# Layer-norm statistics of two key chunks on VectorE instead of TensorE and ScalarE, in an eight-core transformer layer

**Profile.** The page is one execution under the profiler, slowest core; times in us unless marked ns, Lnnn a source line. Parts: engine busy times, 40 slices in busy tenths (PEclk is TensorE's granted clock), DMA queues, the critical chain, the costliest instruction groups (busy, mean ns, idle before and its releaser), DMA issues.

```text
span 134.5 us, 4718 instructions; the slowest of 8 cores (132.1 to 134.5 us)
## 1 busy us (share of the span) xinstructions
PE 127.5 (95%) x1734; PEld 103.0 (77%) x1734; DVE 103.2 (77%) x325; ACT 81.4 (61%) x223; POOL 56.2 (42%) x125
## 2 busy tenths in 40 slices
...
GB/s 110 178 241 316 309 333 112 7 214 32 229 13 234 46 204 136 104 12 2 2 5 6 0 5 0 10 1 7 0 5 5 0 0 5 2 5 0 20 7 20
DMA packets 4614, 9.87 MB, mean 73 GB/s; under 512 B 1776, under 2 KB 2800, under 8 KB 4592
## 3 DMA queue, kind: packets, MB, share of 16 engines
...
...
## 4 chain that ended last, share of the span: by engine, by line
PE 82%; DMA 5%; POOL 5%; DVE 3%; issue 2%; ACT 1%; POOLq 0%; DVEq 0%
PE ring L738 55%; PE acc L738 14%; PE ring L748 4%; DMA maxima<-mturned 4%; PE ring L793 3%; PE ring L933 2%; POOL prek L544 2%; PE ring L977 2%; DMA qbd<-maxima 2%; POOL qbd L554 1%; ACT square L620 1%; POOL rstd L512 1%; DVE pmax L1085 1%; PE ring L845 1%; DVE hot L1161 1%
## 5 line engine op out<-in xcount | busy, mean ns | idle before, releaser
L647 ACT ACTIVATE prob<-ring 128x512 f32<-128x512 f32 (+3 forms) x96 | 39.3, 481 | 13.9 <-PE ring L738 13.4
L1085 DVE TENSOR_REDUCE pmax<-ring 128x1 f32<-128x512 f32 x48 | 31.6, 681 | 1.8 <-PE ring L738 1.6
L738 PE MATMUL ring<-qbd,kst 128*128 128x512 f32 (+2 forms) x96 | 29.6, 377 | 1.3 <-DMA qbd<-maxima 1.3
L738 PE MATMUL ring<-kst,qbd 128*128 128x512 f32 (+1 forms) x80 | 27.8, 401 | 0.4 <-issue 0.2
L566 POOL TENSOR_SCALAR_AFFINE_SELECT prob<-prob 128x64 f32<-128x64 f32 x64 | 15.8, 257 | 26.0 <-ACT prob L647 24.6
L738 PEld LDWEIGHTS ring<-qbd,kst 128*128 128x128 f32 x96 | 16.5, 189 | 4.9 <-DMA qbd<-maxima 1.7
L1082 DVE CUSTOM_DVE_ANT_0 masked<-ring,two 128x256 f32<-128x256 f32 (+1 forms) x32 | 17.4, 547 | 2.2 <-PE ring L738 2.1
L738 PEld LDWEIGHTS acc<-prob,vext 128*9 128x9 f32 x768 | 15.5, 91 | 3.2 <-issue 2.3
L738 PE MATMUL acc<-prob,vext 128*9 128x128 f32 (+7 forms) x768 | 17.9, 242 | 0.0
L738 PEld LDWEIGHTS ring<-kst,qbd 128*128 128x128 f32 x80 | 14.1, 188 | 4.3 <-issue 0.8
L594 POOL COPY loose_w<-ew 128x384 f32 x14 | 7.4, 552 | 11.8 <-PE ring L738 11.8
(11 more groups left out here) (169 smaller groups left out, 227.6 us busy)
## 6 DMA issues: line engine op xcount, KB each, us to landing
...
```

Source lines behind the costliest of these rows:

```text
L647: act.activation(prob[:, u % NPROB, :, col0(u):], scores[:, :, col0(u):], ACT.Exp, scale=SCALE).then_inc(read_sem("scores", u), 1)
L738: return nc.tensor.matmul(o, a, b, start=start, stop=stop, skip_group_check=True)
L1085: dve.tensor_reduce(found, bank("max", q)[:, 0:w], AX, ALU.max).then_inc(read_sem("max", q), 1)
```

**Timings so far.**

- time, median of 3 runs: 136.06 us (135.87 to 136.32)
- the profiled execution's own time: 136.6 us
- its span, slowest of 8 cores (132.1 to 134.5): 134.5 us
- PE matmul busy: 127.5 us, 95% of the span
- DVE (VectorE) busy: 103.2 us, 77%
- ACT (ScalarE) busy: 81.4 us, 61%
- POOL (GpSimd) busy: 56.2 us, 42%
- granted TensorE clock, mean of each core: 0.998 to 1.000
- DMA, whole span: 9.87 MB

**Task.**

```python
x = x + attention(layernorm(x), W_Q, W_K, W_V, W_O)      # 2048 tokens, D = 128, 16 heads of 8, rotary, causal
x = x + ffn(layernorm(x), router_w, router_bias, gate_w, up_w, down_w, sgate_w, sup_w, sdown_w)
def layernorm(x, eps=1e-5):
    m = mean(x); v = var(x)
    return (x - m) / sqrt(v + eps)
# ffn: softmax router, 4 of 32 experts of width 128, weights renormalised, silu(gate) * up, down; plus a shared expert of 512
```

**Patch.** Chunks 3 and 4 no longer go through `dev` and `squares`. Their tokens are loaded once more in natural layout (`xk`, two loads of 256 KB), and VectorE takes their statistics as it does for the queries. The order of the first loads is new, `xq` is loaded from the SyncE queue, and the spin ahead of `dev:1` is gone. The task lists of all engines are new. Some evacuations and copies have moved between engines, and some waits name another semaphore.

```diff
-SPIN = {("dev", 1): 10, ("K", 0): 2}
+SPIN = {("K", 0): 2}
+NATURAL = (3, 4)
-FIRST_LOADS = 4
+LOADS = (4, 0, 1, 0, 1, 2, 1, 0, 0)
 PE_ORDER = """
-center@6 dev:1@0 K:0@6 dev:2@1 K:1@2 K:2@0 dev:3@1 V:1@6 rows:0,0@2 rows:0,1@1 rows:0,2@3 rows:0,3@4 dev:4@5 rows:1,0@4 rows:1,1@0 rows:1,2@1
-rows:1,3@2 max:0@3 max:1@4 rows:2,0@0 max:2@1 rows:2,1@2 max:3@0 max:4@3 max:5@4 max:6@1 max:7@0 max:8@6 K:3@3 V:2@4 max:9@1 K:4@2 V:3@5 max:10@4
+dev:1@6 center@0 K:0@6 K:1@0 dev:2@1 V:1@6 K:2@2 rows:0,0@1 rows:0,1@3 V:2@0 rows:0,2@1 rows:0,3@3 rows:1,0@6 K:3@0 max:0@6 max:1@1 rows:1,1@2
+rows:1,2@3 rows:1,3@4 max:2@6 rows:2,0@2 rows:2,1@3 max:3@1 max:4@2 max:5@4 rows:2,2@6 max:6@1 max:7@3 max:8@5 max:9@2 K:4@0 V:3@6 max:10@1 V:4@4
...
 ACT_ORDER = """
-center dev:1 dev:2 hi:0 dev:3 hi:1 rows:0,0 rows:0,1 rows:0,2 rows:0,3 hi:2 rows:1,0 rows:1,1 rows:1,2 rows:1,3 rows:2,0 V:1 dev:4 rows:2,1 V:2 V:3
+dev:1 center hi:0 dev:2 hi:1 V:1 V:2 rows:0,2 rows:0,3 rows:1,0 hi:2 rows:1,1 rows:1,2 rows:1,3 rows:2,0 rows:2,1 rows:2,2 hi:3 V:3 V:4 rows:2,3
...
 DVE_ORDER = """
-stats:0 var:1 rope:0 sum:0 var:2 rope:1 sum:1 rope:2 sum:2 max:0 var:3 max:1 max:2 max:3 max:4 max:5 whole:0,0 max:6 whole:0,1 var:4 whole:0,2 mt:0
-rope:3 max:7 max:8 max:9 max:10 max:11 whole:1,0 whole:1,1 whole:1,2 mt:1 max:12 max:13 max:14 max:15 rope:4 max:16 max:17 max:18 whole:2,0 max:19
+stats:0 var:1 rope:0 sum:0 rope:1 sum:1 var:2 rows:0,0 rows:0,1 kstats:3 rope:2 sum:2 kstats:4 max:0 rope:3 max:1 max:2 max:3 max:4 max:5 whole:0,0
+max:6 whole:0,1 whole:0,2 mt:0 max:7 max:8 max:9 max:10 max:11 max:12 whole:1,0 whole:1,1 whole:1,2 mt:1 max:13 max:14 max:15 rope:4 max:16 max:17
...
 POOL_ORDER = """
-pad rstd:0 scale:0 rstd:1 scale:1 zero rstd:2 scale:2 lo:0 lo:1 queries:0 lo:2 queries:1 queries:2 rstd:3 scale:3 rstd:4 sum:3 lo:3 scale:4 causal:0
+pad rstd:0 scale:0 rstd:1 scale:1 lo:0 rstd:2 scale:2 lo:1 rstd:3 queries:0 scale:3 lo:2 queries:1 rstd:4 sum:3 lo:3 queries:2 scale:4 causal:0
...
+            load_turned(1)
             sp.dma_start(one[:, 0:O_WO], one_in[:, 0:O_WO]).then_inc(s["w_in"], 16)
-            load_turned(1)
+            sp.dma_start(xq[:], xq_in).then_inc(s["xq_in"], 16)
             load_turned(0)
-            load_turned(2)
             sp.dma_start(two[:, 0:T_MASK], two_in[:, 0:T_MASK]).then_inc(s["tab_in"], 16)
-            for n in range(3, NCH):
+            for n in range(2, NCH):
                 load_turned(n)
+            for k in range(len(NATURAL)):
+                sp.dma_start(xk[:, k * CT:(k + 1) * CT], xk_in[:, k * CT:(k + 1) * CT]).then_inc(xk_in_s[k], 16)
...
-            act.dma_start(xq[:], xq_in).then_inc(s["xq_in"], 16)
...
+            def keys_statistics(n):
+                i = NATURAL.index(n) * CT
+                dve.wait_ge(xk_in_s[NATURAL.index(n)], 16)
+                statistics(range(NA + i, NA + i + CT), [xk[:, i + t] for t in range(CT)], TILE0[n])
```

More of the change, by code:

```diff
@@ L135 @@
[L135 to L150, removed]
@@ new lines @@
+max:11@3 max:12@6 rows:2,3@2 rows:3,0@1 max:13@3 max:14@4 scores:0@6 scores:1@2 max:15@1 scores:2@5 scores:3@3 scores:4@6 scores:5@2 rows:3,1@4
+scores:6@1 scores:7@5 max:16@3 max:17@6 av:0 max:18@1 scores:8@2 scores:9@3 max:19@4 scores:10@6 scores:11@5 max:20@1 scores:12@0 scores:13@2
+scores:14@3 max:21@4 scores:15@6 max:22@1 max:23@5 av:1 max:24@4 max:25@0 rows:3,2@1 max:26@5 rows:3,3@2 max:27@3 max:28@4 max:29@1 out:0@0 rows:4,0@6
+av:2 av:3 scores:16@6 max:30@2 scores:17@3 max:31@4 scores:18@5 scores:19@0 max:32@6 max:33@1 scores:20@2 rows:4,1@3 max:34@4 scores:21@5 scores:22@0
@@ new lines @@
+scores:23@6 max:35@2 max:36@1 max:37@5 out:1@0 av:4 scores:24@6 max:38@1 scores:25@4 max:39@2 scores:26@3 av:5 max:40@6 scores:27@1 scores:28@4
+max:41@5 max:42@2 scores:29@3 rows:4,2@0 scores:30@6 out:2@1 scores:31@4 max:43@3 rows:4,3@5 max:44@6 max:45@2 max:46@0 max:47@4 av:6 av:7 scores:32@6
+max:48@1 out:3@5 scores:33@2 max:49@0 scores:34@3 scores:35@6 max:50@4 max:51@2 scores:36@1 aT:0@5 max:52@3 scores:37@0 max:53@6 y:0@5 scores:38@4
+scores:39@1 scores:40@2 max:54@5 scores:41@0 av:8 av:9 scores:42@4 max:55@6 scores:43@0 max:56@1 scores:44@5 max:57@2 x2T:0@3 scores:45@4 scores:46@6
@@ new lines @@
+max:58@0 scores:47@5 lg:0@3 scores:48@1 max:59@4 scores:49@6 max:60@2 scores:50@5 scores:51@1 max:61@0 scores:52@3 max:62@6 scores:53@4 scores:54@5
+max:63@2 max:64@1 scores:55@0 max:65@3 av:10 scores:56@6 scores:57@2 max:66@0 scores:58@1 scores:59@3 scores:60@4 max:67@6 sgate:0@5 scores:61@2
+scores:62@3 max:68@6 scores:63@0 max:69@1 max:70@4 max:71@2 rank:0@3 count:0@0 out:4@6 av:11 av:12 av:13 max:72@4 scores:64@0 scores:65@1 max:73@2
+max:74@3 scores:66@5 scores:67@4 sup:0@6 scores:68@2 max:75@3 before:0@5 scores:69@4 max:76@0 scores:70@1 max:77@6 scores:71@2 scores:72@5 rpT:0@3
@@ new lines @@
+gather:0,0@4 max:78@0 number:0@1 scores:73@3 max:79@6 part:6@2 scores:74@0 over:0@4 scores:75@3 scores:76@6 scores:77@5 gu:0,0@0 gu:0,1@1 av:14 av:15
+hT:0,0@6 scores:78@0 scores:79@1 scores:80@2 scores:81@3 gather:0,1@4 wT:0@5 scores:82@0 out:5@1 gather:0,2@2 scores:83@3 scores:84@4 scores:85@6
+scores:86@0 scores:87@5 hT:0,1@1 overw:0@3 av:16 scores:88@6 scores:89@2 scores:90@0 out:6@1 scores:91@3 scores:92@4 turned:0,0@5 scores:93@6
+scores:94@1 scores:95@2 av:17 gu:0,2@0 gu:0,3@6 av:18 av:19 gu:0,4@1 av:20 down:0,0@0 out:7@6 turned:0,1@2 hT:0,2@0 turned:0,2@3 aT:1@6 part:0@4
@@ new lines @@
+hT:0,3@5 y:1@6 down:0,1@0 down:0,2@2 gu:0,5@6 down:0,3@5 x2T:1@3 part:1@0 hT:0,4@1 lg:1@2 part:2@6 hT:0,5@3 down:0,4@1 sgate:1@4 count:1@0 rank:1@5
+part:3@6 sup:1@0 before:1@1 gather:1,0@5 rpT:1@2 gather:1,1@1 number:1@3 down:0,5@4 gu:1,0@5 gu:1,1@6 gu:1,2@3 gu:1,3@2 turned:1,0@6 hT:1,0@0 wT:1@1
+over:1@4 sdown part:4@6 overw:1@0 hT:1,1@1 turned:1,1@4 part:5@0 hT:1,2@3 gather:1,2@5 hT:1,3@6 down:1,0@1 down:1,1@0 gu:1,4@2 down:1,2@6 gu:1,5@1
+down:1,3@0 combine:0 combine:1 hT:1,4@2 turned:1,2@3 combine:2 hT:1,5@6 combine:3 down:1,4@0 down:1,5@6 combine:4 combine:5
@@ L160 @@
[L160 to L163, removed]
@@ L164 @@
-copy:1,4 tanh:1,2 copy:1,5 Y:1,0 wT:1 tanh:1,3 overw:1 gather:1,2 turned:1,1 tanh:1,4 Y:1,1 tanh:1,5 Y:1,2 Y:1,3 turned:1,2 Y:1,4 Y:1,5
+dev:1 center hi:0 dev:2 hi:1 V:1 V:2 rows:0,2 rows:0,3 rows:1,0 hi:2 rows:1,1 rows:1,2 rows:1,3 rows:2,0 rows:2,1 rows:2,2 hi:3 V:3 V:4 rows:2,3
+rows:3,0 exp:0 exp:1 exp:2 exp:3 exp:4 exp:5 exp:6 rows:3,1 exp:7 exp:8 exp:9 exp:10 exp:11 hi:4 exp:12 exp:13 exp:14 rows:3,2 sums:0 exp:15 rows:3,3
+rows:4,0 exp:16 sums:1 exp:17 exp:18 exp:19 exp:20 exp:21 exp:22 exp:23 rows:4,1 exp:24 exp:25 sums:2 exp:26 exp:27 exp:28 exp:29 exp:30 rows:4,2
@@ new lines @@
+exp:31 rows:4,3 sums:3 exp:32 exp:33 exp:34 exp:35 aT:0 exp:36 exp:37 exp:38 exp:39 exp:40 exp:41 exp:42 exp:43 exp:44 x2T:0 exp:45 exp:46 exp:47
+exp:48 exp:49 exp:50 exp:51 exp:52 exp:53 exp:54 x2h:0 exp:55 exp:56 exp:57 exp:58 exp:59 exp:60 sums:4 exp:61 exp:62 exp:63 stanh:0 route:0 exp:64
+exp:65 exp:66 exp:67 exp:68 exp:69 exp:70 rpT:0 exp:71 exp:72 gather:0,0 exp:73 exp:74 sums:5 exp:75 tanh:0,0 tanh:0,1 exp:76 exp:77 exp:78 exp:79
+exp:80 exp:81 exp:82 exp:83 exp:84 exp:85 exp:86 exp:87 sums:6 overw:0 exp:88 exp:89 exp:90 exp:91 exp:92 exp:93 exp:94 exp:95 tanh:0,2 tanh:0,3
@@ L165 @@
+sums:7 tanh:0,4 turned:0,1 hT:0,3 Y:0,1 turned:0,2 tanh:0,5 x2h:1 Y:0,2 x2T:1 hT:0,5 Y:0,3 route:1 stanh:1 gather:1,1 copy:1,1 tanh:1,0 tanh:1,1
+turned:1,0 wT:1 copy:1,3 tanh:1,2 copy:1,12 overw:1 tanh:1,3 copy:1,13 copy:1,14 hT:1,1 hT:1,3 tanh:1,4 Y:1,1 turned:1,1 Y:1,2 tanh:1,5 hT:1,4 hT:1,5
+Y:1,4 Y:1,5
 """
 DVE_ORDER = """
-stats:0 var:1 rope:0 sum:0 var:2 rope:1 sum:1 rope:2 sum:2 max:0 var:3 max:1 max:2 max:3 max:4 max:5 whole:0,0 max:6 whole:0,1 var:4 whole:0,2 mt:0
-rope:3 max:7 max:8 max:9 max:10 max:11 whole:1,0 whole:1,1 whole:1,2 mt:1 max:12 max:13 max:14 max:15 rope:4 max:16 max:17 max:18 whole:2,0 max:19
@@ L169 @@
[L169 to L176, removed]
@@ L177 @@
-hT:0,2 turned:0,0 inverse:6 out:6 hidden:0,3 inverse:7 out:7 Y:0,1 copy:0,5 gather:0,2 hT:0,3 y:1 add:0 stats2:1 turned:0,1 wT:0 norm2:1 half:0,4
-half:0,5 hidden:0,4 x2l:1 add:1 route:1,0 overw:0 route:1,1 route:1,2 route:1,3 route:1,4 Y:0,2 route:1,5 hidden:0,5 cover:1,0 cover:1,1 route:1,6
-rp:1 add:2 fixed:1,0 cover:1,2 hT:0,4 cover:1,3 Y:0,3 cover:1,4 route:1,7 route:1,8 route:1,9 turned:0,2 cover:1,5 Y:0,4 route:1,10 add:3 cover:1,6
-fixed:1,1 hidden:1,0 shidden:1 route:1,11 hT:0,5 route:1,12 route:1,13 hidden:1,1 number:1 copy:1,6 add:4 hT:1,0 loose:1 Y:0,5 hT:1,1 copy:1,7
@@ L181 @@
-hidden:1,2 hidden:1,3 copy:1,8 hT:1,2 copy:1,9 copy:1,10 copy:1,11 hT:1,3 add:5 hidden:1,4 hidden:1,5 hT:1,4 hT:1,5 end
+stats:0 var:1 rope:0 sum:0 rope:1 sum:1 var:2 rows:0,0 rows:0,1 kstats:3 rope:2 sum:2 kstats:4 max:0 rope:3 max:1 max:2 max:3 max:4 max:5 whole:0,0
+max:6 whole:0,1 whole:0,2 mt:0 max:7 max:8 max:9 max:10 max:11 max:12 whole:1,0 whole:1,1 whole:1,2 mt:1 max:13 max:14 max:15 rope:4 max:16 max:17
```

(112 more changed lines are left out.)

24 lines of the change are left out of this document (3 added, 21 removed).

**Predicted.** TensorE was taken to bound the kernel from 25 us on. Its 2.1 us of removed work, plus about 1 us net of earlier start, less about 0.6 us late, made 2.5 us: 136.06 to 133.6 us, range 131.8 to 135.7.

**After the run.** Slower: a run takes 2.0% more time than it did.

The changed kernel is slower: 139.09 us (median of 4 runs, 137.68 to 139.66) against 136.17 us, a ratio of 1.0202 with a 95% interval of 1.0124 to 1.0280. The forecast was 133.6 us.

What follows compares the result with a forecast made beforehand.

Steps and rivals of the forecast that it cites:

- TensorE sets the time from 25 us on: From 25 us on TensorE has a matmul under way without a gap, 10.00 of 10.00 us and later 20.00 of 20.00.
- 2.1 us of TensorE's work go, and the unused transposes of 2.31 us: Ahead of 20 us two `dev` groups of 1.06 us each go, taking about 2 us off TensorE; ten idle transposes also go.
- The start comes about 2 us earlier, VectorE's statistics stick out by 1.1 us of it: Before the first maximum, `dev:1` starts perhaps 2 us earlier; 3.2 us of statistics exceed VectorE's 2.07 us idle; about 1 us net gain.
- The late stages give back about 0.6 us: In the late stages, lists change without less work, which costs about 0.6 us of the gain.
- The strongest way to the other side: Query tiles still wait for GpSimd's chain, VectorE's 1.1 us delay the first maximum: 137.2 us; chance of slower by over 0.3%: 0.10.

**Why the prediction was wrong.**

The forecast was 133.6 us from 136.06; measured were 139.09 us, 2.0% above the kernel before. The main cause is the loading of expert numbers into registers. Before an engine copies the routed experts' weights, it loads the numbers that say which expert each of 16 blocks takes. The new task lists scatter each engine's copies over the blocks, and the code loads the whole range between an engine's first and last block, which for VectorE's first load and ScalarE's load now begins at entry 1. VectorE's load for the first query tile grew from 1.05 to 2.53 us, ScalarE's for the second from 0.94 to 3.24 us; both came onto the chain of waits that leads to the last instruction, and TensorE stood idle for 1.3 and 1.5 us behind them. Widening the ranges to multiples of four, with everything else kept, cut these loads to 1.09 and 1.19 us and took the ratio to the kernel before from 1.0202 (1.0124 to 1.0280) to 0.9984 (0.9954 to 1.0014): about 3.0 us. Both gaps went with it, and with the first of them most of the falls of the clock told of below.

The loads are not all of the miss. With them repaired the change brought 0.2 us where 2.5 were forecast, so the early gain failed too.

Point by point:

- *TensorE sets the time from 25 us on.* Nearly right for the kernel before; on its slowest core TensorE waited for 1.3 us at 46 us, for the row maxima to come back by DMA. In the changed kernel it also has gaps at 87 and 119 us where it had none.
- *2.1 us of TensorE's work go, and the unused transposes of 2.31 us.* The work went: the products with the centring matrix fell from 4.2 to 2.3 us and the unused transposes from 5.5 to 3.3 us, though all of TensorE's busy time fell only from 127.5 to 124.9 us. That this shortens the end by 2.1 us was wrong. With the new early part and the old late lists the kernel took 136.66 us, a ratio of 0.9988 (0.9948 to 1.0027), with the same 124.9 us of TensorE work. The time became idle time, part of it from 15 to 20 us (4.56 us busy before, 3.85 in that kernel). Another 0.85 us of idle time, between 51 and 55 us, came from joining the two lists, so up to about 0.9 us of gain may hide there.
- *The start comes about 2 us earlier, VectorE's statistics stick out by 1.1 us of it.* VectorE's first rotary step did come 2.0 us earlier (7.98 after 9.99 us), but the first exp only 0.6 us (28.8 after 29.4), where this step and the one above had put 3.1 us together. The statistics took about 1.3 us per chunk (13.10 to 14.46 and 17.12 to 18.42 us), not 1.6. But VectorE also got two more evacuations (0.76 us) ahead of the first maximum, took the rotary step of chunk 3 up right behind it, and ran at 4.93 of 5 us from 15 to 20 us. Leaving the statistics out brought the first exp forward by 1.0 us; the ratio went from 0.9988 to 0.9951 (0.9930 to 0.9972), which is not clear of noise. So the term is right in kind: the statistics cost the start about as much as the 1.1 us said; the earlier start to set against it was smaller at the end.
- *The late stages give back about 0.6 us.* This step turned a missing gain into a loss. It was a guess with no row behind it, while the diff changed every late list and with them the ranges of the register loads. Measured it was 1.0202 against 0.9988, about 2.9 us, and nearly all of it the loads: with them repaired the ratio is 0.9984, and what the new late order costs beyond them is, apart from the noise, at most the 0.9 us of that joint.
- *The strongest way to the other side* (the first maximum delayed, the freed time spent waiting, 137.2 us) named the wrong place. The first maximum wasn't late: it started on VectorE at 18.42 us, where it was 19.05 before.

The low clock adds to it. After the gap at 87 us 2 of 8 cores ran at 1.2 in place of 2.4 GHz (granted clock 0.50 from 90.5 to 92.5 us on the slowest) and lost about 1.6 us to the others. Over all executions 11 of 32 cores lost it so. With ScalarE's load alone repaired the gap stayed, 14 of 56 cores lost the clock, and the ratio was 1.0071 (1.0028 to 1.0114). With the ranges widened and the gap gone it was 3 of 104.

The Trainium skill, page "Runtime: NRT & Kernel Launch", section "Instruction fetch mechanics", puts TENSOR_LOAD at about 200 ns per register, even in bulk; the page speaks of loads from HBM, and these come from a tile in SBUF. The loads that begin at entry 1 or 6 come near it (3.24 us for 14 is 231 ns each, 2.47 us for 10 is 247 ns). Those that begin on a multiple of four don't: 1.19 us for 16 is 74 ns each, and there the measurement decides.

What stays open: with the loads repaired the median core's span was 1.0 us below that of the kernel before (132.0 against 133.0), but the slowest core's was 134.0 us in both. In one execution of each the median core's 81st exp was 3.1 us ahead of the kernel before (86.4 after 89.5) and its last add 1.8 us; where the difference went was not followed. Different waits for the maxima's way through DMA (0 to 1.4 us by core) are seen in the trace; no run took them away. How much of the 3.0 us is the loads' gaps and how much the clock that fell after the first of them was not taken apart either.
